# Turning the quantized tile on VectorE and ScalarE instead of by a DMA transpose

## The edit

The DMA transpose of `rq` is gone, with the waits that guarded its buffers. VectorE now transposes `rq` in 32x32 blocks into `rq_blocks` (one instruction of 128x1024 bf16), and the blocks are then copied to the partitions where they belong: 16 copies of 32 partitions by 256 elements, 12 by VectorE and 4 by ScalarE. They stand behind `stack_h` on VectorE and behind `move_h` on ScalarE. `ffn` waits for both shares. The last tile, quantized in two parts, does the same in two parts.

```diff
--- before.py
+++ after.py
@@ -278,6 +278,7 @@
             h1_ps = sem("h1_ps")
             turned_loaded = [sem(f"turned_loaded{b}") for b in range(2)]
             main_done = sem("main_done")
+            rq_blocks_done = sem("rq_blocks_done")
             masked_done = sem("masked_done")
             h_hi_done = sem("h_hi_done")
             ht_ones = sem("ht_ones")
@@ -292,12 +293,13 @@
             rounded_done = sem("rounded_done")
             nan_done = sem("nan_done")
             rq_done = sem("rq_done")
-            rqt_in = sem("rqt_in")
-            rqt_last_in = [sem(f"rqt_last_in{n}") for n in range(2)]
+            rqt_done = [sem(f"rqt_done{e}") for e in range(2)]
             f_ps = [sem(f"f_ps{h}") for h in range(2)]
             x1b_done = sem("x1b_done")
             out_done = [sem(f"out_done{h}") for h in range(2)]
             out_stored = [sem(f"out_stored{b}") for b in range(2)]
+
+            rq_blocks = sb("rq_blocks", [P, D], BF16, p2)
 
             def turned(operand, h):
 
@@ -331,6 +333,18 @@
             last_parts = (range(0, G1_COL[2] // P), range(G1_COL[2] // P, KC))
             rqt_last = xbuf[:, 0, 0:D // 2].bitcast(BF16)
 
+            def blocks_of(tile):
+                return tile.rearrange("p (k q j) -> p k q j", q=4, k=KC)
+
+            def move_rq(engine_move, share, to, ks=range(KC)):
+
+                ks = slice(ks.start, ks.stop)
+                for a, q in moves[share]:
+                    cols = slice(q * D // 4, (q + 1) * D // 4)
+                    source = rq_blocks[32 * a:32 * a + 32, cols].rearrange("p (k j) -> p k j", k=KC)
+                    rows = to[32 * q:32 * q + 32, :].rearrange("p (k n) -> p k n", k=KC)
+                    last = engine_move(rows[:, ks, 32 * a:32 * a + 32], source[:, ks])
+                last.then_inc(rqt_done[share], 1)
 
         with nc.Block() as block:
 
@@ -493,11 +507,6 @@
                     sp.dma_start(out_t[bass.ds(t, 1)].rearrange("a p n -> (a p) n"), obuf[:, b, :])\
                       .then_inc(out_stored[b], 16)
 
-                def turn_rq(to, ks):
-
-                    cols = slice(ks.start * P, ks.stop * P)
-                    return sp.dma_start_transpose(to[:, cols].rearrange("p (k n) -> p k n", n=P), rq[:, cols])
-
                 def tile(t, b, first, lag, more):
                     if more >= 1:
                         if not first:
@@ -509,11 +518,6 @@
                             if not first:
                                 load_a(which, 1 - b, j)
                             load_b(which, 1 - b, j)
-                    if not first:
-
-                        sp.wait_ge(s_const, 32)
-                        sp.wait_ge(rq_done, t)
-                        turn_rq(rqt, range(KC)).then_inc(rqt_in, 16)
                     if lag:
                         store_out(t - 2, b)
                     if more == 2:
@@ -530,9 +534,6 @@
                     tile(i + 1, 1, False, True, 2)
                 tile(TILES - 2, 0, False, True, 1)
                 tile(TILES - 1, 1, False, True, 0)
-                for n, ks in enumerate(last_parts):
-                    sp.wait_ge(rq_done, TILES + n)
-                    turn_rq(rqt_last, ks).then_inc(rqt_last_in[n], 16)
                 store_out(TILES - 2, 0)
                 store_out(TILES - 1, 1)
                 for b in range(2):
@@ -669,10 +670,17 @@
                 act.wait_ge(bias_loaded, 16)
                 act.activation(bias_h[:, :], bias_raw[:, :], ACT.Copy).then_inc(bias_split, 1)
 
+                def turn_rq(t):
+
+                    act.wait_ge(rq_blocks_done, t + 1)
+                    move_rq(copy, 0, rqt[:, :])
+
                 def tile(t, b, lag, loads):
 
                     act.wait_ge(h_lo_done, t + 1)
                     move_h(copy, 0)
+                    if lag:
+                        turn_rq(t - 1)
                     if loads is not None:
                         turned_hi(t + 1, 1 - b, loads)
                     if lag:
@@ -693,6 +701,10 @@
                     tile(i + 1, 1, True, half + 2)
                 tile(TILES - 2, 0, True, TILES // 2)
                 tile(TILES - 1, 1, True, None)
+                for n, ks in enumerate(last_parts):
+
+                    act.wait_ge(rq_blocks_done, TILES + n)
+                    move_rq(copy, 0, rqt_last, ks)
 
             @block.vector
             def _(dve):
@@ -832,7 +844,7 @@
                 tile(TILES - 1, 1, 8 * (TILES - 2), 64 * (TILES - 1), False)
 
 
-                def quantize(n, tiles, turned, freed, cols=slice(0, D), g=2):
+                def quantize(n, tiles, cols=slice(0, D), g=2):
 
                     v, w = val[:, cols], power[:, cols]
                     dve.wait_ge(val_done[g], tiles)
@@ -848,14 +860,17 @@
                     dve.tensor_scalar(nan_or_0[:, cols], rounded[:, cols], OVERFLOW_C, 0.0, ALU.mult, ALU.mult)\
                        .then_inc(nan_done, 1)
                     dve.wait_ge(nan_done, n)
-                    if turned is not None:
-
-                        dve.wait_ge(rqt_in, 16 * turned)
-                    if freed is not None:
-
-                        dve.wait_ge(f_ps[1], freed)
                     dve.tensor_tensor(rq[:, cols], rounded[:, cols], nan_or_0[:, cols], ALU.add)\
                        .then_inc(rq_done, 1)
+
+                def turn_rq(n, to, ks=range(KC)):
+
+                    part = slice(ks.start, ks.stop)
+                    dve.wait_ge(rq_done, n)
+                    dve.transpose(rq_blocks[:, :].rearrange("p (q k j) -> p k q j", q=4, k=KC)[:, part],
+                                  blocks_of(rq[:, :])[:, part]).then_inc(rq_blocks_done, 1)
+                    dve.wait_ge(rq_blocks_done, n)
+                    move_rq(dve.tensor_copy, 1, to, ks)
 
                 def turned_lo(t, b):
                     for h in range(2):
@@ -891,8 +906,10 @@
 
                 def tile(t, b, lag, more):
                     if lag >= 1:
-                        quantize(t, t, *((t - 1, t - 1) if lag >= 2 else (None, None)))
+                        quantize(t, t)
                     stack_h(t)
+                    if lag >= 1:
+                        turn_rq(t, rqt[:, :])
                     if lag >= 2:
                         finish(t - 2, b)
                     if more:
@@ -913,7 +930,8 @@
                 tile(TILES - 2, 0, 2, True)
                 tile(TILES - 1, 1, 2, False)
                 for n, ks in enumerate(last_parts):
-                    quantize(TILES + n, TILES, TILES - 1, None, slice(ks.start * P, ks.stop * P), n + 1)
+                    quantize(TILES + n, TILES, slice(ks.start * P, ks.stop * P), n + 1)
+                    turn_rq(TILES + n, rqt_last, ks)
                 finish(TILES - 2, 0)
                 finish(TILES - 1, 1, bank_t)
 
@@ -1002,7 +1020,8 @@
 
                 def ffn(t):
 
-                    pe.wait_ge(rqt_in, 16 * (t + 1))
+                    for e in range(2):
+                        pe.wait_ge(rqt_done[e], t + 1)
                     for h in range(2):
                         for k in range(KC):
                             last = pe.matmul(bank_f[:, h, :], rqt[:, k * P:(k + 1) * P],
@@ -1011,7 +1030,9 @@
 
                 def last_ffn():
                     for n, ks in enumerate(last_parts):
-                        pe.wait_ge(rqt_last_in[n], 16)
+
+                        for e in range(2):
+                            pe.wait_ge(rqt_done[e], TILES + n)
                         for h in range(2):
                             for k in ks:
                                 last = pe.matmul(bank_t[:, h, :], rqt_last[:, k * P:(k + 1) * P],
```

## The program it belongs to

```python
def _L1_ffn_ref(inp, weight, bias, input_scale, weight_scale):
    x_q = _quant_fp8(x, 1.0 / input_scale)
    w_q = _quant_fp8(weight, 1.0 / weight_scale)
    acc = jnp.einsum('ni,io->no', x_q.astype(jnp.float32), w_q.astype(jnp.float32))
    out = acc * (input_scale * weight_scale) + bias
...
x = x + _L0_ffn_ref(_L0_cond_ref(x, ...), ...)
x = x + _L1_ffn_ref(_L1_cond_ref(x, ...), ...)
```

## Where the time went without the edit

| | |
|---|---|
| time, median of 3 runs | 2070.12 us (2068.82 to 2071.15) |
| profiled execution: time, span | 2070.12 us, 2068.3 us |
| TensorE matmul busy | 2022.6 us (98%) |
| VectorE busy | 1438.4 us (70%) |
| ScalarE busy | 381.3 us (18%) |
| GpSimd busy | 517.7 us (25%) |
| TensorE busy, VectorE busy from 1080 to 2030 us (stage two) | 944.47 us, 732.91 us of 950 |
| DMA share in the same stretch | 0.58 |
| DMA transpose `rqt<-rq`, 63 times, from issue to landing | 3.1 / 3.4 / 4.3 us (min, median, max) |

### Profiler output for the unedited kernel

How to read it: one execution, slowest core, us unless ns; L and a number is a source line. 1 busy time by engine, 2 the same in 40 slices (tenths; PEclk the granted TensorE clock), 3 DMA queues, 4 the chain that set the end, 5 groups by cost and what they waited for, 6 DMA issues and landing times.

```text
span 2068.3 us, 36401 instructions
## 1 busy us (share of the span) xinstructions
PE 2022.6 (98%) x11969; PEld 1898.7 (92%) x12032; DVE 1438.4 (70%) x3786; ACT 381.3 (18%) x1052; POOL 517.7 (25%) x470
## 2 busy tenths in 40 slices
PE   7998999999999999999999999999999999999998
PEld 6998999999999999999988888888888888888887
DVE  6798987555555555555557777777777777777777
ACT  3111111111111111111111221211211211211211
POOL 3654411111111111111112222222322322222322
PEclk8999999999999999999999999999999999999999
DMA  7753443333333333333354556556556556556553
GB/s 237 238 172 118 140 125 103 93 107 107 96 93 111 106 94 93 113 105 93 93 175 145 157 154 168 160 157 166 159 161 164 157 164 163 155 168 159 155 170 112
DMA packets 220193, 289.85 MB, mean 140 GB/s; under 512 B 97795, under 2 KB 169477, under 8 KB 220166
## 3 DMA queue, kind: packets, MB, share of 16 engines
q1 hardware_dynamic: 220166, 289.56, 48.4%
HBM read 163.62 MB, written 109.05 MB: 132 GB/s over the span
## 4 chain that ended last, share of the span: by engine, by line
PE 90%; DVE 7%; issue 1%; SPq 1%; DMA 1%; ACT 0%; DVEq 0%; ACTq 0%
PE bank_g L946 12%; PE bank_g L948 12%; PE bank_g L947 12%; PE bank_g L1000 12%; PE bank_g L999 12%; PE bank_g L998 11%; PE bank_f L1008 10%; PE bank_t L929 5%; PE bank_g L1043 1%; PE bank_g L973 1%; PE bank_g L974 1%; PE bank_g L975 1%; DVE hwt L317 1%; DVE wq_pow L751 1%; DVE x1buf L812 1%
## 5 line engine op out<-in xcount | busy, mean ns | idle before, releaser
L946 PE MATMUL bank_g<-w0h,st_h 128*128 128x384 f32 (+1 forms) x1536 | 525.5, 342 | 18.6 <-DVE x1buf L812 15.3
L948 PE MATMUL bank_g<-w0h,st_l 128*128 128x384 f32 (+1 forms) x1536 | 524.0, 341 | 0.0
L947 PE MATMUL bank_g<-w0l,st_h 128*128 128x384 f32 (+1 forms) x1536 | 523.7, 341 | 0.0
L998 PE MATMUL bank_g<-w1h,st_h 128*128 128x352 f32 x1536 | 506.6, 330 | 2.9 <-DVE st_l L863 2.5
L1000 PE MATMUL bank_g<-w1h,st_l 128*128 128x352 f32 x1536 | 497.3, 324 | 0.0
L999 PE MATMUL bank_g<-w1l,st_h 128*128 128x352 f32 x1536 | 496.4, 323 | 0.0
L863 DVE TENSOR_TENSOR st_l<-xbuf,st_h 128x512 fp32r<-128x512 f32 x128 | 213.2, 1708 | 186.6 <-ACT st_h L663 186.6
L552 POOL TENSOR_TENSOR xbuf<-xbuf,b_base_sb 128x1024 f32<-128x1024 f32 x64 | 153.7, 2402 | 704.2 <-PE bank_t L929 690.7
L946 PEld LDWEIGHTS bank_g<-w0h,st_h 128*128 128x128 f32 x1536 | 292.0, 190 | 21.7 <-DVE st_l L711 17.0
L998 PEld LDWEIGHTS bank_g<-w1h,st_h 128*128 128x128 f32 x1536 | 289.6, 189 | 11.0 <-DVE st_l L863 2.8
L947 PEld LDWEIGHTS bank_g<-w0l,st_h 128*128 128x128 f32 x1536 | 291.6, 190 | 0.0
(11 more groups left out here) (79 smaller groups left out, 2085.6 us busy)
## 6 DMA issues: line engine op xcount, KB each, us to landing
xbuf<-x SPq DMA_DIRECT2D x64, 512.0 KB, 3.8
x_scratch<-x1buf SPq DMA_DIRECT2D x64, 512.0 KB, 2.9
x1t_scratch<-x_blocks SPq DMA_DIRECT2D x256, 128.0 KB, 2.2
xbuf<-x1t_scratch SPq DMA_DIRECT2D x64, 512.0 KB, 3.6
x1buf<-x_scratch SPq DMA_DIRECT2D x64, 512.0 KB, 5.1
out<-obuf SPq DMA_DIRECT2D x64, 512.0 KB, 2.7
b_stack<-b_split SPq DMA_DIRECT2D x384, 64.0 KB, 3.5
raw<-a_split SPq DMA_DIRECT2D x128, 128.0 KB, 4.1
```

Of the source, the lines that this page charges most:

```text
L946: pe.matmul(to, st_h[:, rows], w0h[:, k, cols], start=(k == 0), stop=False)
L947: pe.matmul(to, st_h[:, rows], w0l[:, k, cols], start=False, stop=False)
L948: last = pe.matmul(to, st_l[:, rows], w0h[:, k, cols], start=False, stop=(k == KC - 1))
L998: pe.matmul(to, st_h[:, rows], w1h_k[:, k, cols], start=(k == 0), stop=False)
```

## Timing with the edit

Change in run time: +3.8%.

The changed kernel took 2148.59 us (median of 4 runs, 2144.24 to 2149.89) against 2069.47 us of the kernel before in the same comparison: a ratio of 1.0383, 95% interval 1.0368 to 1.0397, so 79 us slower.

A forecast was written before the change was run, and what follows sets the result against it. VectorE was to become the bound: 12.59 + 1.25 + 3.2 = 17.0 us a tile against TensorE's 15.47. 1.57 us times 62 tiles is 97 us, plus some 4 us at the end: 2171 us, 8 in 10 between 2105 and 2245.

The forecast's parts named there:

- TensorE sets the pace, VectorE idles 2.88 us a tile: Stage two before the change: TensorE takes 15.47 us a tile; VectorE idles 2.88 us, working or held up for 12.59.
- Removing the DMA transpose gives TensorE nothing: Stage two: the transpose lands 3.4 us after its issue at 1508.19, well before its product at about 1513.5; no gain.
- the copies: VectorE's twelve 32x256 copies per tile: about 0.27 us each, 3.2 us together with rounding.
- The block transpose: VectorE's one 128x1024 transpose per tile, priced by the f32 form at 1.25 us.
- GpSimd's add will hold up a quantizing step instead of `st_l`: VectorE's tile in stage two: the add should hold up an operation of `quantize`, so 2.2 us stays in the sum.
- that case with copies of 0.2 us: Rival: collision harmless, copies near 0.2 us; VectorE 14.5 us, TensorE stays the bound, near 2070 us; the same 0.07.
- the end of the program: Behind the loop: the last tile's two parts, first copies ahead of second quantizing, cost some 4 us more.
- 97 us in the loop: Stage two: VectorE's 17.0 us against TensorE's 15.47 adds 1.57 us a tile, times 62 tiles.
- VectorE's serial sum is the pace: Stage two: VectorE's order is serial with `turned_lo` at its end, so its 17.0 us a tile becomes the bound.

## Afterwards

### Why the prediction held, and where its sizes were off

**Main cause.** The change gives VectorE 4.09 us more work a tile (the block transpose and twelve copies, from 1522.71 to 1526.80 us in the trace after), where it had 2.88 us of idle time. VectorE becomes the engine that sets the pace: a tile goes from 15.47 to 16.55 us, 68 of the 78 us of span. Two runs show it from both sides. With the DMA transposes kept and VectorE doing the same transpose and copies into a tile that nobody reads, the kernel took 2150.87 us, the changed one 2148.59, and VectorE waited only 1.3 us for other engines in 930 us of stage two. With eight of the twelve copies left out and the rest of the change in place, a tile took 15.57 us (the whole 2095.55 us, 15 us of which came from a wait that this run added ahead of stage two). The time is thus VectorE's load and neither the new way of the operand nor the new waits.

**"TensorE sets the pace, VectorE idles 2.88 us a tile": held.** TensorE was busy 925.79 of 930 us in stage two before and 865.99 after.

**"Removing the DMA transpose gives TensorE nothing": held.** Issued at 1508.19 us and landed 3.4 us later, it was there ahead of the product at 1513.49, and TensorE had no wait for it from 1100 to 2030 us. With the transposes kept beside VectorE's added work, the time was the same within about 0.1%, 2150.87 to 2148.59; there the transpose landed about when VectorE's late output step ended.

**The step that was mis-sized: the copies.** The prediction took 0.27 us for one copy of 32x256 bf16 and 3.2 us for twelve, from a 32x64 f32 copy of 187 ns plus 0.42 ns for each further element. They take 2.77 us together, 0.23 each. The 0.42 ns was the whole length of a 1024-element operation over its elements, fixed part included. The page of the profile after the change has both copies (busy us, mean ns | idle before):

```profile
L346 DVE COPY rqt<-rq_blocks 32x256 bf16<-32x256 bf16 x756 | 169.6, 224 | 11.3
L319 DVE CAST hwt<-hw_parts 32x64 fp32r<-32x64 f32 x768 | 148.5, 193 | 11.8
```

That is 31 ns for 192 more elements, 0.16 ns each, across a change of type. By the Trainium skill, "VectorE: DVE Perf Modes", the section on the perf-mode tier table, a copy between SBUF tiles runs at four elements a cycle for bf16 and two for f32; an estimate by that page: 256 bf16 elements take 64 cycles and 64 f32 elements 32, a difference of 33 ns at the page's 0.96 GHz. This trace agrees with its 31. With 2.77 in the sum, 12.59 + 1.25 + 2.77 is 16.61 us; 16.55 was measured. The block transpose was taken at the f32 price, 1.25 us, and the bf16 one took 1.25.

**"GpSimd's add will hold up a quantizing step instead of `st_l`": held, with its size.** `st_l` went from 3.46 to 1.28 us, and `rounded<-val,power` from 1.23 to 3.30. With GpSimd adding only half of the columns that step took 2.21 us and the kernel 2120.87. By the Trainium skill, "SBUF — State Buffer", the section "SBUF: two separate sides", VectorE and GpSimd share one pair of ports as an exclusive lock: an instruction of VectorE in a 2-port perf mode, or with two SBUF inputs where the one of GpSimd reads SBUF, and an instruction of GpSimd exclude each other for their whole length. The rows agree: the add of 3.08 us started at 1514.84, but ended 2.24 us behind the end of the VectorE operation that was running (1515.68), and the next one ended 1.09 us behind the add. Had I let this collision vanish from the sum, it would have been 14.9 us a tile (12.59 - 2.17 + 1.25 + 3.2), under TensorE's 15.47, and the forecast no change. The prediction's figure for that case with copies of 0.2 us, 14.5, doesn't come out of its terms, which give 14.1 (12.59 - 2.17 + 1.25 + 2.4); the conclusion drawn from it, no change, is the same.

**The other mis-sized step: the end of the program.** The prediction had 4 us for the last tile's two parts. The changed kernel has 8.8 us more behind the last `st_l` pair: 4.9 us for the two parts and 4.0 us for the turn of the tile before, which lies there in full (1.25 and 2.77 us with their gaps), with no idle time left to take it in, and for which the prediction had no term. With the last tile alone changed, the end grew by only 3.5 us, since GpSimd's last add, which holds up a quantizing step by 2.0 us in the changed kernel and by 2.2 before, held up nothing in that run. So 97 us in the loop was 68, 4 us at the end was 8.8, and the two misses partly cancel: 101 predicted, 79 measured.

**What I had believed beside it, and lost.** In the prediction VectorE's serial sum is the pace. That held for its own order and failed for two others. With the output step put ahead of the turn the same work took 2320.08 us: GpSimd's add, which starts 3 us behind the output step, falls on the copies (4.93 instead of 2.77 us), and VectorE and TensorE wait for each other in turn, 19.28 us a tile in the mean, with the product at half of TensorE's clock in two of three tiles. With four copies moved to ScalarE, which shed 0.9 us of VectorE's sum, the kernel took 2167.93 us, slower than the changed one, because ScalarE's copies stand ahead of `st_h` and `val`, which VectorE waits for.

### To carry to other kernels

Before work moves from a DMA queue to an engine, take that engine's idle time in one tile of the loop, not its busy share of the whole span: VectorE was busy 70% here and had room for 2.9 us, and 4.1 us came. Then sum the engine's row of the tile with the time it is held up by GpSimd kept in, and price small copies by the difference between two sizes, with the fixed part apart. After that follow each ring of waits that the new work lies in, as an engine that is mostly idle can still be a long part of one: ScalarE was busy 38% of stage two where its eight copies made the ring of 16.90 us.

### What the hardware showed that I had not expected

- Twelve bf16 copies between partition groups took 2.77 us on VectorE (0.23 each) and ScalarE's eight took 3.40 us (0.43 each), so moving a copy to ScalarE costs almost twice what it saves.
- In the loop the hold-up of VectorE by GpSimd's add (2.4 us in the shortest record, up to 3.4 where an operation of VectorE was running at its start) was 2.1 to 2.2 us wherever it fell: on `st_l`, on a quantizing step, on the bf16 copies of 32x256. It can vanish, though: with the last tile alone changed, the last add ran beside the bf16 block transpose (0.85 us) and the copies of 32x160 (2.88 us for twelve), and both took what they take with no add beside them (0.84 and 2.87 us).
- With the output step ahead of the turn, TensorE idled 2.5 to 2.9 us before each product. In two of three tiles it was then granted 0.50 of its clock, the 1.2 GHz level, and the product's 16 matmuls took 5.30 us; in the third, behind the same idle time (2.56 us), it kept 1.00 and they took 3.61. Behind idle times of about 1.1 us, in the changed kernel, the granted clock of the stage was 1.00.
